# A six-stage decoder on one core: the last two chunks of the first attention in another order, and the layer norm's loads moved

## What was changed

The computation is the same. In slot 30 TensorE and ScalarE leave out the turn of the output, the product with Wo and the copy of its result; they do them inside slot 31: the turn behind the first scores, the product behind the turn of the decayed solution. ScalarE takes the solution of chunk 31 within slot 30, ahead of the squares. SyncE issues the loads of tiles 0 to 6 of `xf` within slot 31, once the last weights are made and chunks 0 to 30 are stored; the layer norm itself loads only tile 7.

```diff
 def layer_norm(...)
-                for t in range(NT):
-                    sp.dma_start(xf[:, :, cols[t]], x_in[:, :, cols[t]]).then_inc(x_here[t], 16)
+                sp.dma_start(xf[:, :, cols[NT - 1]], x_in[:, :, cols[NT - 1]]).then_inc(x_here[NT - 1], 16)
 def mesa_attention(...), SyncE, slot
+                if last(n):
+                    sp.wait_ge(s["pm_done"], ONE + 4 * NCH)
+                    sp.wait_ge(s["stored"], ONE + 16 * n)
+                    for k in range(NT - 1):
+                        sp.dma_start(xf[:, :, k * W:(k + 1) * W], x_out[:, :, k * W:(k + 1) * W]).then_inc(x_here[k], 16)
                 if n is not None:
                     sp.wait_ge(s["wo_moved"], ONE + n + 1)
...
 TensorE, slot
                 if n is not None:
                     scores(n, p, 0)
+                if last(n):
+                    turn_out(n - 1)
...
                     scores(n, p, 1)
                     turn_decayed(n)
+                    if last(n):
+                        through_wo(n - 1)
                     from_segment(n, c, 0)
...
-                if n is not None:
+                if n is not None and not last_but_one(n):
                     turn_out(n)
...
-                if n is not None:
+                if n is not None and not last_but_one(n):
                     through_wo(n)
...
 ScalarE, slot
-                    act.wait_ge(s["solved"], ONE + g + 1)
-                    take_solution(n, c)
+                    if not last(n):
+                        act.wait_ge(s["solved"], ONE + g + 1)
+                        take_solution(n, c)
                     turn_solution(n)
...
                     state_decay(n)
+                if last(n):
+                    turn_out(n - 1)
...
                     take_decayed(n)
+                if last(n):
+                    take_out(n - 1)
...
+                if last_but_one(n):
+                    take_solution(n + 1, c + 1)
                 if n is not None:
                     square(n)
...
-                if n is not None:
+                if n is not None and not last_but_one(n):
                     turn_out(n)
...
-                if n is not None:
+                if n is not None and not last_but_one(n):
                     take_out(n)
```

More of the change, by code:

```diff
@@ L95, in store_stream, with layer_norm @@
     st.close()
-def layer_norm(nc, name, xf, mean_w, eps_ln, x_out=None, x_in=None, next_loads=None, kept=None):
+def layer_norm(nc, name, xf, mean_w, eps_ln, x_out=None, x_in=None, next_loads=None, kept=None, x_here=None):
     LAG = 2
@@ L115, in layer_norm @@
     ln_done, rs_done, norm_done, stored = (st.sem(n) for n in ("ln_done", "rs_done", "norm_done", "stored"))
-    x_here = [st.sem(f"x_here{t}") for t in range(NT)] if x_in is not None else None
     cols = [slice(t * W, (t + 1) * W) for t in range(NT)]
@@ L1910, in sparse_attention, with mesa_attention @@
     st.close()
-def mesa_attention(nc, xf, io, eps, x_out, h_added):
+def mesa_attention(nc, xf, io, eps, x_out, h_added, x_here):
     L = 128
@@ L2033, in schedule, with last_but_one, last @@
             slot(NCH - RING + c, NGRP - SEG + c // 2, None, None, c)
+    def last_but_one(n):
+        return isinstance(n, int) and n == NCH - 2
+    def last(n):
+        return isinstance(n, int) and n == NCH - 1
     st.start_counters()
@@ L2045, in slot @@
             def slot(n, g, p, a, c):
-                last = p is not None and isinstance(p, int) and p >= NCH - RING
+                ending = p is not None and isinstance(p, int) and p >= NCH - RING
                 if n is not None:
@@ L2053, in slot @@
                     sp.sem_inc(s["carrier"], 1)
-                    if not last or c + 2 < RING:
+                    if not ending or c + 2 < RING:
                         sp.dma_start(xs[:, c % 2], io["x"][:, :, bass.ds((p + 2) * L, L)]).then_inc(s["x_here"], 16)
@@ L2816, in decoder @@
     if 1 in STAGES:
-        mesa_attention(nc, xf, io, eps, x_out, h_added)
+        x_here = [whole.sem(f"x_here{t}") for t in range(NT)]
+        mesa_attention(nc, xf, io, eps, x_out, h_added, x_here)
         loads = opened(mixture)
-        layer_norm(nc, "ln0a", xf, mean_w, eps, x_in=x_out, next_loads=loads)
+        layer_norm(nc, "ln0a", xf, mean_w, eps, x_in=x_out, next_loads=loads, x_here=x_here)
     else:
```

## The computation

```python
qs = cg_solve(h_kk + diag_lamb, q_t, 30)          # one 16x16 system for each token and head
o_t = einsum('bhi,bhij->bhj', qs, h_kv)           # h_kk, h_kv decay and grow with each token
og = o * sigmoid(x @ gate_w1 @ gate_w2)
og = og * rsqrt(mean(og * og, axis=-1) + 1e-5)    # for each head
x = layernorm(x + (og * norm_weight) @ Wo)
```

## Baseline

| | before |
|---|---|
| time, median of 3 | 4756.27 us (4756.09 to 4760.13) |
| the profiled execution, its own time | 4754.84 us |
| its span in the profile | 4753.0 us |
| TensorE busy | 3844.5 us (81%) |
| VectorE busy | 3196.3 us (67%) |
| ScalarE busy | 2036.9 us (43%) |
| last two chunks, 1781.0 to 1832.3: TensorE busy | 36.8 us |
| mean granted TensorE clock, 1781.0 to 1806.3 | 0.50 |

### One profiled run, no edit

How to read it: one execution, slowest core, us unless ns; L and a number is a source line. 1 busy time by engine, 2 the same in 40 slices (tenths; PEclk the granted TensorE clock), 3 DMA queues, 4 the chain that set the end, 5 groups by cost and what they waited for, 6 DMA issues and landing times. The chain is left out here.

```text
span 4753.0 us, 64240 instructions
## 1 busy us (share of the span) xinstructions
PE 3844.5 (81%) x19294; PEld 2535.6 (53%) x19310; DVE 3196.3 (67%) x7347; ACT 2036.9 (43%) x4483; POOL 501.5 (11%) x695
## 2 busy tenths in 40 slices
PE   6566666666666637778989999899998999999999
PEld 3344444454454434344655555434445777777776
DVE  4999999999999993876767777634445333333333
ACT  5344444444444412775655556565653111111112
POOL 1111111111111111211000001101110000000000
PEclk7566666666666657999999999899999999999999
DMA  0000000000000001000000000000003000000001
GB/s 21 7 8 9 7 10 7 8 7 8 10 7 8 7 7 44 28 22 10 1 2 1 1 1 1 23 0 0 0 0 133 9 9 10 1 10 9 9 5 67
DMA packets 53045, 62.69 MB, mean 13 GB/s; under 512 B 6319, under 2 KB 34657, under 8 KB 52016
## 3 DMA queue, kind: packets, MB, share of 16 engines
q1 hardware_dynamic: 50672, 58.53, 3.7%
q0 software_dynamic: 1024, 0.28, 0.2%
q10 hardware_dynamic: 1088, 0.84, 0.1%
HBM read 42.83 MB, written 16.25 MB: 12 GB/s over the span
## 5 line engine op out<-in xcount | busy, mean ns | idle before, releaser
L2707 DVE TENSOR_TENSOR mesa_far_products<-mesa_far_products 128x128 f32<-128x128 f32 (+22 forms) x656 | 399.6, 609 | 3.3
L2699 DVE TENSOR_TENSOR mesa_far_products<-mesa_U 128x1760 f32<-128x1760 f32 (+3 forms) x224 | 401.5, 1793 | 0.0
L1840 DVE TENSOR_REDUCE nsa_top<-nsa_scores 128x4 f32<-128x256 f32 (+2 forms) x384 | 181.6, 528 | 111.4 <-PE nsa_scores L1521 93.2
L2148 PE MATMUL mesa_bank<-mesa_identity,mesa_k_beta 128*128 128x128 f32 x64 | 21.2, 434 | 281.4 <-ACT mesa_solution L2298 281.4
L2190 PE MATMUL mesa_bank<-mesa_v,mesa_weights 128*128 128x16 f32 x1024 | 186.6, 325 | 73.9 <-DVE mesa_weights L2636 55.6
L2190 PEld LDWEIGHTS mesa_bank<-mesa_v,mesa_weights 128*128 128x128 f32 x1024 | 184.7, 274 | 110.5 <-DVE mesa_weights L2636 84.0
L2139 PE MATMUL mesa_bank<-mesa_kk,all_x 128*128 128x136 f32 x1024 | 206.0, 362 | 42.1 <-issue 34.2
L2350 ACT ACTIVATE all_x<-mesa_bank 128x512 f32<-128x512 f32 x128 | 76.0, 597 | 364.0 <-DVE mesa_weights L2636 338.2
L2123 PE MATMUL mesa_bank<-mesa_log_f_upto,mesa_after 128*128 128x512 f32 x256 | 225.6, 979 | 6.1 <-ACT all_x L2350 5.2
L2139 PEld LDWEIGHTS mesa_bank<-mesa_kk,all_x 128*128 128x128 f32 x1024 | 186.8, 261 | 61.8 <-issue 59.5
L509 ACT ACTIVATE ffn_hidden_b<-ffn_hidden_b,ffn_row_scales 128x256 f32<-128x256 f32 x128 | 65.0, 507 | 327.4 <-DVE ffn_hidden_b L567 327.4
(11 more groups left out here) (493 smaller groups left out, 9669.7 us busy)
## 6 DMA issues: line engine op xcount, KB each, us to landing
x_out<-all_x SPq DMA_DIRECT2D x16, 512.0 KB, 6.5
all_x<-x_out SPq DMA_DIRECT2D x15, 512.0 KB, 7.8
mesa_x_chunk<-in_x SPq DMA_DIRECT2D x32, 128.0 KB, 2.5
mesa_x_residual<-in_x SPq DMA_DIRECT2D x32, 128.0 KB, 2.5
x_out<-mesa_wo_out SPq DMA_DIRECT2D x32, 128.0 KB, 2.2
x_out<-ffn_x_tile SPq DMA_DIRECT2D x7, 512.0 KB, 3.1
ffn_h_w<-in_h1T SPq DMA_DIRECT2D x3, 1024.0 KB, 11.4
ffn_h_w<-in_h2T SPq DMA_DIRECT2D x3, 1024.0 KB, 15.3
```

Source lines behind the costliest of these rows:

```text
L1840: dve.tensor_reduce(mx[:, u, r, :], S_[:, :, cols], AX.X, ALU.max).then_inc(s["max_done"], 1)
L2699: a = step(dve.tensor_tensor(far_p[:, 0:rows * size, :].rearrange("p (i j) s -> p i j s", i=rows), U[:, 0:rows, r:DH + 1, :], U[:, r, 0:ro ...
L2707: a = step(dve.tensor_tensor(far_p[:, 0:half * size, :], far_p[:, 0:half * size, :], far_p[:, (left - half) * size:left * size, :], ALU.add))
```

## Measured

Run time stayed within half a per cent, down by 0.31%.

The changed kernel took 4744.48 us in the median of 9 runs (4738.50 to 4747.05); the kernel before, measured beside it, 4759.81 us (9 runs, 4755.30 to 4762.26). The ratio is 0.9969, 95% interval 0.9959 to 0.9980: about 15 us faster, between 9.5 and 19.5. That is twice the 7 us of the forecast.

The account below looks back on a forecast made before the run. No engine was taken as saturated: steps wait on other engines, then the norm waits for its first tile. Terms 3.6 + 2.9 = 6.5 us, 7 us with the clock, gave likeliest 4749.3 us, range 4744.5 to 4753.0.

Parts of the forecast that it names:

- The weave: Last two attention chunks: solution of chunk 31 taken 6.7 us sooner, less 0.7 and 2.4 us; chunk ends 3.6 us sooner.
- The clock: TensorE's clock, at half in these stretches, may rise a little sooner when TensorE waits less; 6.5 us becomes 7 us.
- The loads: Seven norm tiles load under chunk 31: 3.9 us of waiting saved, 1.0 us lost to a later last store; gain 2.9 us.
- The norm: Layer norm behind its first tile: the rest is paced by TensorE as before, so no further gain.

## Looking back

### Why the prediction had the direction and only half of the gain

**The main cause.** The kernel became 15 us faster (ratio 0.9969, interval 0.9959 to 0.9980) by three things. Weaving the last two chunks shortened the stretch from the solution of chunk 30 to the last store by some 6 us, the largest share: it took between 52.4 and 53.8 us in the traces with the old order and between 46.5 and 48.7 us with the new one. Loading seven tiles under the last chunk took the wait between that store and the norm's first product from 8.4 to 4.6 us. And some 5 us came from a side effect: the 8 semaphores of the tiles moved out of the norm's stage, 9 instead of 17 are cleared behind it, and every later instruction of VectorE, ScalarE, GpSimd and SyncE stands two places earlier. With only those semaphores moved and the work as before the kernel took 4752.4 us against 4758.3 (ratio 0.9991, 0.9982 to 1.0000); with 8 unused semaphores put into the norm's stage the changed kernel lost its extra gain and stood at 0.9980, about 9.5 us (4748.0 us against 4757.3); with 8 unused ones in the outer stage the kernel before did not change (0.9999). From the norm's first product to the end it is 2912.3 to 2917.0 us in the four traces with 17 cleared and 2908.0 to 2910.6 in the six with 9.

**The step that failed.** The prediction added up only what lies at the place of the change, 3.6 + 2.9 us and half a microsecond for the clock, 7 us, and gave nothing to the stages behind the norm. They gave about 5 us. These lines of the change, which the shortened diff leaves out, do it:

```diff
 def layer_norm(...)
-    x_here = [st.sem(f"x_here{t}") for t in range(NT)] if x_in is not None else None
...
 def decoder(...)
+        x_here = [whole.sem(f"x_here{t}") for t in range(NT)]
```

The other terms were too small as well: the runs give 5.0 us for the order of the chunks instead of 3.6, 3.8 us for the loads instead of 2.9, and, as an estimate from the means of the traces (53.1 and 47.1 us for the woven stretch), about 1 us for the clock instead of half a one.

The measured 4744.48 us lies on the lower end of the range (4744.5 to 4753.0), and it is luck that it lies no further off. The range started from 4756.27 us and so allowed at most 11.8 us of gain; beside the changed kernel the one before took 4759.81 us, and the gain was 15.3 us. The likeliest time, 4749.3 us, comes close to the 4748.0 us of the changed kernel with the clears put back, but that one gained 9.3 us and not 7. The chance given to a gain over 0.2% was 0.22, and the gain was 0.31%.

**The weave, mechanism right, sizes off.** The step said: the solution is taken 6.7 us sooner, 0.7 us goes to the norm's steps on ScalarE, 2.4 us to the output product, 3.6 us are left. In two executions that both ran this stretch at a granted clock of 0.50 the solution of chunk 31 came 26.80 us behind that of chunk 30 before and 20.01 after, 6.8 us sooner. Ahead of the scores nothing was lost: 3.06 us from the solution's copy to them before, 3.07 after, since TensorE's transposes, ready last, hid ScalarE's squares, logarithm and exponential. From the turn of the decayed solution to the products with the weights it went from 1.24 to 3.04 us, 1.8 us and not 2.4. That leaves 5.0 us, not 3.6. The first products with the weights took 0.14 us less besides, 3.43 against 3.57 us, at a granted clock of 0.50 in both.

**The clock.** The step said half a microsecond, from a clock that stood at half in these stretches and may rise a little sooner when TensorE waits less. It stood at half up to 1806.3 us (granted clock 0.50), but the first trace of the kernel before had 0.94 from 1806.6 to 1810.5, up to the first scores of chunk 31, and 0.60 at the start of the norm. No run shows that it rises sooner when TensorE waits less. What they show is that it differs between executions of one program: in one of the changed kernel it was 1.00 from 1809.9 to 1811.8 and in the other 0.50 up to 1825.7, and of the two traces of the kernel before only the first had the 0.94, while the other stood at 0.50 from 1806 to 1832. In one trace of the changed kernel the products behind the woven stretch took 1.86 us, in another 3.43 us, so the clock gives 0 to 2.2 us there, by the execution. The traces of before vary as well, 52.4 or 53.8 us.

**The loads.** The step said 3.9 us less 1.0 us for a store that queues behind them. The 3.8 us came; the 1.0 us did not. The loads were issued at 1813.2 and not at 1816.5 (1.3 us of that because chunk 30 itself began sooner in this trace), moved 352 GB/s from 1815.8 to 1824.5 and not the estimated 280, and the DMA share fell from 0.98 in the last microsecond ahead of the store, issued at 1825.0, to 0.50 in the half microsecond behind it. The store landed 2.2 us after its issue, as before, and from it to SyncE's first issue in the norm it stayed 4.60 us, against 4.56. With the old order of the chunks, where the loads began 12.2 us ahead of the store, it was 4.58 us.

**The norm.** The step said that the rest of the norm is paced by TensorE as before, and it was. Its first product took 3.75 us in the changed kernel and 3.68 before, and the norm from there on 27.88 and 27.80 us, of which TensorE was busy 24.5 in both, at a mean granted clock of 0.93 and 0.94.

**What stays open.** Of the 5 us, 1.4 us are seen instruction by instruction: 0.36 us in each of four rounds of the sparse attention. Other steps of about 0.35 us in the later stages moved to other instructions; what they add was not worked out. By the means of the four and the six traces, the sparse attention is 1.9 us shorter with 9 cleared, the quantised feed-forward part 1.2, the slot stage 0.9 and the rest 0.7 together. Part of that may lie where TensorE's clock falls at the ends of stages; this is not shown. The quantised feed-forward part took 222.2 to 224.6 us with 17 cleared and 221.8 to 223.9 with 9, the slot stage 538.3 to 541.2 and 538.6 to 539.1. Those ranges overlap; with ten traces it is not settled whether the place of the instructions moves the clock too. At the end of the feed-forward part the clock fell in the kernel before (windows; the granted clock is the number behind the five engines' busy times)

```profile
2110.00:2120.00 10.00, 5.71 (x37) 3.69 (x38) 2.12 (x4) 4.60 (x6) 0.00 (x0) 0.69 0.00 0
2120.00:2130.00 10.00, 5.51 (x14) 2.75 (x15) 0.42 (x1) 1.76 (x2) 2.48 (x2) 0.50 0.18 54
```

and hardly in the changed kernel:

```profile
2099.20:2109.20 10.00, 4.87 (x44) 3.43 (x44) 2.44 (x5) 5.39 (x8) 0.26 (x1) 1.00 0.01 2
2109.20:2119.20 10.00, 4.87 (x8) 1.89 (x8) 2.41 (x3) 2.01 (x2) 3.56 (x3) 0.83 0.40 120
```

The same program can have more than one such course (this part took 224.6 and 223.7 us in two executions of the kernel before, and with the loads alone moved, 9 cleared, it was 223.9 us), so this pair of windows alone says nothing on the change.

### What to carry to other kernels

At the end of a stage in which engines wait for each other, starting the next chunk ahead of the finished one's tail can pay even where it puts 1.8 us of product in the way: here it gave 5 us of 53.8 at an equal granted clock of 0.50. A gain twice as large as what the changed stretch shows in the trace is a sign that something else moved, here the number of small instructions ahead of a long program. A kernel with the same work and only that difference (4752.4 us against 4758.3), and one that puts it back into the changed kernel (a gain of 9.3 us instead of 15.3), tell it; without them the 5 us would have been put down to the weave or the loads.

### What the runs showed of the hardware that was not expected

In this kernel the number of small instructions ahead of the later stages changes the time of those stages: 4.7 us lie between the means of the traces with 17 and with 9 clears. With two clears fewer on VectorE behind the first norm, pauses of about 0.36 us moved from some instructions to others, nearly the same in each execution of one layout: 9.07 to 9.10 us against 8.72 or 8.73 us for the same 15 operations of the sparse attention, in four and in six traces. In one such pause VectorE had its scores and its next register instruction came 0.37 us later (0.47 after the one before it, against 0.10). The runs do not show what the pause is. The pauses moved in about equal number (12 steps longer, 12 shorter), and in the sparse attention they add up to 1.4 us.
